# Attention over two query chunks at once, with the normalisation moved from the projection into the attention stage

### What does this kernel compute?

```python
scores = jnp.einsum('bqhd,bkhd->bhqk', qh, kh) / np.float32(np.sqrt(hd))
bias = rel_table[_rel_bucket(n)]
scores = scores + jnp.transpose(bias, (2, 0, 1))[None]
attn = jax.nn.softmax(scores, axis=-1)
ctxv = jnp.einsum('bhqk,bkhd->bqhd', attn, vh).reshape(Bb, n, hid)
attn_out = ctxv @ w_out + b_out
x = x + g_msa[:, None, :] * attn_out
```

### What does the change do?

Two query chunks (a half) advance together: step `t` is now key tile `t % HALF // 2` of chunk `t // HALF * 2 + t % 2`, with `HALF` = 32. The two chunks of a half fill the four quarters of `av` and `sums`, so copies to `cx` and `sx` come twice for a pair. The row sums of a half go to DRAM, come back spread over all partitions (`rc`), are inverted by VectorE, go to DRAM again and come back broadcast (`ix`); GpSimd multiplies, ScalarE makes the upper part, GpSimd the lower, and both parts are stored. Fixed steps say where each engine does this in its program. SyncE's program for a pair is in a new order. In `unit`, the reduction writes its unused output back to PSUM. The projection loads the parts and has no inverse, no addition, no multiplication and no split.

```diff
+        def tile(t):
+            return t // HALF * 2 + t % 2, t % HALF // 2
-        TAKE_AT = {(c + 1) * QB + 2: c for c in range(NQC - 1)}
+        INVERT_AT, SCALE_AT, UPPER_AT, LOWER_AT = 14, 22, 28, 30
 # SyncE
+            def invert(n, h):
+                sp.wait_ge(sum_taken, n * 2 + h + 1 + START)
+                sp.dma_start(g["sums"][bass.ds(n * 2 + h, 1), :, :].rearrange("o i s -> (o i) s"), sx[0:P:HD, :]).then_inc(sx_out, 16)
+                sp.wait_ge(sx_out, n * 32 + (16 * h + 16) + START)
+                sp.dma_start(rc[:, h, :], g["sums"][bass.ds(n * 2 + h, 1), :, :].rearrange("o i (j x) -> (o i j) x", x=4 * CH // P)).then_inc(rc_in, 16)
+            def spread(n, h):
+                sp.wait_ge(rc_done, n * 2 + h + 1 + START)
+                sp.dma_start(g["inverse"][bass.ds(n * 2 + h, 1), :, :].rearrange("o i (j x) -> (o i j) x", x=4 * CH // P), rc[:, h, :]).then_inc(rc_out, 16)
+                sp.wait_ge(rc_out, n * 32 + (16 * h + 16) + START)
+                sp.wait_ge(scaled, n * 2 + h + START)
+                for i in range(4):
+                    sp.dma_start(ix[HD * i:HD * i + HD, :], g["inverse"][bass.ds(n * 2 + h, 1), i, :].to_broadcast([HD, CH])).then_inc(ix_in, 16)
             def pair(n, u, ahead, last):
                 if ahead:
                     sp.wait_ge(av_mm, n * DUOS + A0 + START)
                     load(n + 2, (u + 2) % SETS)
-                for qc in range(NQC):
-                    if qc == NQC - 1 and not last:
-                        maxima(n + 1, (u + 1) % SETS)
-                    store(n, qc)
+                if begun:
+                    store(n - 1, 0)
+                    invert(n - 1, 1)
+                    spread(n - 1, 1)
+                    store(n - 1, 1)
+                invert(n, 0)
+                spread(n, 0)
+                if not last:
+                    maxima(n + 1, (u + 1) % SETS)
 # ScalarE: take_products at steps 2 and HALF + 2, take_sums at 4 and HALF + 4
+            def upper(n, h):
+                act.activation(cx_hi[:, :], cx[:, h, :], ACT.Copy).then_inc(cx_hi_done, 1)
 # VectorE
-                    dve.wait_ge(unit_max, n * UNITS + (e - 1 + U0) + START)
-                    dve.tensor_tensor_reduce(out=trash[:, e % 2, :], in0=scores, in1=wide[:, u, a, at:at + CH],
+                    dve.tensor_tensor_reduce(out=scores, in0=scores, in1=wide[:, u, a, at:at + CH],
+            def invert(n, h):
+                dve.wait_ge(rc_in, n * 32 + (16 * h + 16) + START)
+                dve.reciprocal(rc[:, h, :], rc[:, h, :]).then_inc(rc_done, 1)
             def pair(n, u):
                 for i, (t, (kind, x, y)) in enumerate(turns(n)):
+                    if (kind, y) == ("score", 0) and t == INVERT_AT and begun:
+                        invert(n - 1, 1)
+                    if (kind, y) == ("score", 0) and t == HALF + INVERT_AT:
+                        invert(n, 0)
 # GpSimd
+            def scale(n, h):
+                pool.tensor_tensor(cx[:, h, :], cx[:, h, :], ix[:, :], ALU.mult).then_inc(scaled, 1)
+            def lower(n, h):
+                pool.tensor_tensor(cx_lo[:, :], cx[:, h, :], f32(cx_hi[:, :]), ALU.subtract).then_inc(cx_lo_done, 1)
 # projection
-                for part, dst in zip(g["ctx_t"], (c, c_odd)):
+                for part, dst in ((g["ctx_hi"], c_hi), (g["ctx_lo"], c_lo)):
-            def load_inverse(n, s):
-                for h in range(HB):
-                    ...
-            def divide(n, s):
-                dve.tensor_tensor(c[:, s, :, :], c[:, s, :, :], c_odd[:, s, :, :], ALU.add).then_inc(c_sum_done, 1)
-                dve.tensor_tensor(c[:, s, :, :], c[:, s, :, :], inv[:, s, :, :], ALU.mult).then_inc(c_done, 1)
-                act.activation(c_hi[:, s, :, :], c[:, s, :, :], ACT.Copy).then_inc(c_hi_done, 1)
-                pool.tensor_tensor(c_lo[:, s, :, :], c[:, s, :, :], f32(c_hi[:, s, :, :]), ALU.subtract).then_inc(c_lo_done, 1)
```

More of the change, by code:

```diff
@@ L970, in attention @@
         QUADS = STEP // 4
-        QD, QQ = QB // 2, QB // 4
+        HALF = STEP // 2
+        QD, QQ = HALF // 2, HALF // 4
         ADDED = 4
@@ L981, in attention @@
         cx = sb("cx", [P, 2, CH])
-        sx = sb("sx", [P, 2, CH])
+        sx = sb("sx", [P, CH])
+        ix = sb("ix", [P, CH])
+        cx_hi, cx_lo = sb("cx_hi", [P, CH], F32R), sb("cx_lo", [P, CH], F32R)
+        rc = sb("rc", [P, 2, 4 * CH // P])
         here = pe_ring[:, 0:2, :, :].rearrange("p r a s -> p (r a s)")
-        trash = sb("trash", [P, 2, CH])
         mx = sb("mx", [P, 2 * QB, NCH])
@@ L1012, in attention @@
         sum_taken = sem("sum_taken")
-        cx_out = [sem(f"cx_out{i}") for i in range(2)]
-        sx_out = [sem(f"sx_out{i}") for i in range(2)]
-        E0, A0, Q0, U0 = BANKS, RING // 2 - 1, ADDED // 2 - 1, BANKS
+        sx_out = sem("sx_out")
+        rc_in = sem("rc_in")
+        rc_done = sem("rc_done")
+        rc_out = sem("rc_out")
+        ix_in = sem("ix_in")
+        scaled = sem("scaled")
+        cx_hi_done = sem("cx_hi_done")
+        cx_lo_done = sem("cx_lo_done")
+        cx_out = sem("cx_out")
+        E0, A0, Q0, U0 = BANKS, RING // 2, ADDED // 2 - 1, BANKS
         held = sem("held4")
@@ L1018, in attention @@
         block = ctx.enter_context(nc.Block())
+        def tile(t):
+            return t // HALF * 2 + t % 2, t % HALF // 2
         def segment(t):
-            qc, kt = t // QB, t % QB
+            qc, kt = tile(t)
             lo, hi = max(kt - 1, 4 * qc), min(kt + 1, 4 * qc + 3)
@@ L1085, in maxima @@
                         sp.dma_start(row[:, j], f32(src[SQ * j:SQ * j + SQ, :])).then_inc(m_in, 16)
[L1087 to L1092, removed]
-                for i in range(4):
-                    sp.dma_start(g["sums"][i // 2][bass.ds(n * 2 + i % 2, 1), qc * CH:(qc + 1) * CH],
-                                 sx[HD * i:HD * i + 1, qc % 2, :]).then_inc(sx_out[qc % 2], 16)
+            def invert(n, h):
[3 more added lines that the diff above has]
+                sp.dma_start(rc[:, h, :], g["sums"][bass.ds(n * 2 + h, 1), :, :].rearrange("o i (j x) -> (o i j) x", x=4 * CH // P)).then_inc(rc_in, 16)
@@ new lines, in store @@
+            def store(n, h):
+                sp.wait_ge(cx_lo_done, n * 2 + h + 1 + START)
+                for part, src in ((g["ctx_hi"], cx_hi), (g["ctx_lo"], cx_lo)):
+                    for j in range(2):
+                        qc = 2 * h + j
+                        sp.dma_start(part[bass.ds(n // PB, 1), bass.ds((n % PB) * (2 * HD), 2 * HD), qc * CH:(qc + 1) * CH]
+                                     .rearrange("o p s -> p (o s)"), f32(src[2 * HD * j:2 * HD * (j + 1), :])).then_inc(cx_out, 16)
@@ L1097, in pair @@
             def pair(n, u, ahead, last):
+                begun = not isinstance(n, int) or n > 0
                 if ahead:
@@ L1109, in _ @@
             maxima(0, 0)
+            pair(0, 0, True, False)
             with sp.Fori(0, LOOPS) as i:
-                for u in range(SETS):
-                    pair(i * SETS + u, u, True, False)
-            for n in range(LOOPS * SETS, PAIRS):
+                for j in range(SETS):
+                    pair(i * SETS + (j + 1), (j + 1) % SETS, True, False)
+            for n in range(LOOPS * SETS + 1, PAIRS):
                 pair(n, n % SETS, n + 2 < PAIRS, n == PAIRS - 1)
[L1115 to L1118, removed]
+            store(PAIRS - 1, 0)
+            invert(PAIRS - 1, 1)
+            spread(PAIRS - 1, 1)
+            store(PAIRS - 1, 1)
+            sp.wait_ge(cx_out, 128 * PAIRS + START)
         @block.tensor
@@ L1144, in product @@
             def product(n, u, d):
-                qc, kd = d // QD, d % QD
+                h, kd = d // QD, d % QD
                 if kd == 0:
-                    pe.wait_ge(av_taken, n * NQC + qc + START)
+                    pe.wait_ge(av_taken, n * 2 + h + START)
                 pe.wait_ge(exp_done, n * (2 * STEP) + (4 * d + 4 + E0) + START)
@@ L1150, in product @@
                     t, a = 2 * d + i // 2, i % 2
-                    mm = pe.matmul(av[HD * i:HD * i + HD, :], v[:, u, t % QB, HD * a:HD * a + HD],
+                    mm = pe.matmul(av[HD * i:HD * i + HD, :], v[:, u, kd, HD * a:HD * a + HD],
                                    pe_ring[:, t % RING, a, :], start=kd == 0, stop=kd == QD - 1)
@@ L1155, in total @@
             def total(n, f):
-                qc, kf = f // QQ, f % QQ
+                h, kf = f // QQ, f % QQ
                 if kf == 0:
-                    pe.wait_ge(sum_taken, n * NQC + qc + START)
+                    pe.wait_ge(sum_taken, n * 2 + h + START)
                 pe.wait_ge(added, n * DUOS + (2 * f + 2 + A0) + START)
@@ L1208, in _, with take_products, take_sums @@
         def _(act):
[L1209 to L1217, removed]
+            def take_products(n, h):
+                if not isinstance(n, int) or n > 0:
+                    act.wait_ge(cx_lo_done, n * 2 + (h - 1) + START)
```

(137 more changed lines are left out.)

9 lines of the change are left out of this document (removed).

### What did one profiled run look like?

One profiled execution on the slowest core, in us unless ns is written; L12 is line 12 of the kernel. 1 busy time (PEld: TensorE's weight loads), 2 busy tenths in 40 slices (PEclk: granted clock), 3 DMA queues, 4 the chain that ended last, 5 costly groups with the idle time before them and its releaser, 6 DMA issues. The chain is left out here.

```text
span 3986.8 us, 61413 instructions
## 1 busy us (share of the span) xinstructions
PE 3622.1 (91%) x17724; PEld 2269.8 (57%) x17724; DVE 2333.3 (59%) x4632; ACT 1502.7 (38%) x2628; POOL 1978.1 (50%) x977
## 2 busy tenths in 40 slices
PE   6789989499889999999999999999995769999998
PEld 3677777377634444444444444444432558888877
DVE  3353553434488888888888888888843842222222
ACT  2111111122106666566666666666673121211111
POOL 1334344234206666666666666666674633333333
PEclk8899999799959999999999999999997889999999
DMA  6432122344532222212222211222005930000000
GB/s 236 135 105 84 64 100 69 109 175 171 194 80 59 60 63 60 47 31 54 62 60 60 63 41 32 60 62 60 9 15 165 298 114 32 32 32 32 32 32 32
DMA packets 178954, 320.80 MB, mean 80 GB/s; under 512 B 53795, under 2 KB 70339, under 8 KB 168775
## 3 DMA queue, kind: packets, MB, share of 16 engines
q1 hardware_dynamic: 170437, 311.39, 27.2%
q10 hardware_dynamic: 8256, 6.29, 0.7%
HBM read 219.44 MB, written 103.95 MB: 81 GB/s over the span
## 5 line engine op out<-in xcount | busy, mean ns | idle before, releaser
L1327 POOL TENSOR_TENSOR probs<-probs 128x1024 f32<-128x1024 f32 x512 | 1221.0, 2386 | 737.5 <-ACT probs L1230 737.2
L1230 ACT ACTIVATE probs<-ps 128x512 f32<-128x512 f32 x2048 | 1102.1, 601 | 677.2 <-PE ps L1141 450.1
L1268 DVE TENSOR_REDUCE mx<-ps 128x1 f32<-128x512 f32 x1344 | 872.4, 684 | 134.9 <-PE ps L1136 133.5
L1136 PE MATMUL ps<-k,q 126*128 126x512 f32 x2048 | 802.3, 427 | 41.1 <-DMA v<-v_d 32.4
L1141 PE MATMUL ps<-q,k 128*128 128x512 f32 x2048 | 801.5, 425 | 9.3 <-issue 6.3
L1141 PEld LDWEIGHTS ps<-q,k 128*128 128x128 f32 x2048 | 372.1, 189 | 519.1 <-DVE mx L1268 198.7
L1151 PE MATMUL ps<-probs,v 128*32 128x512 f32 x4096 | 546.6, 606 | 26.3 <-ACT cx L1212 24.1
L1263 DVE CUSTOM_DVE_ANT_0 trash<-ps,wide 128x512 f32<-128x512 f32 x704 | 472.4, 685 | 70.2 <-PE ps L1136 63.1
L1136 PEld LDWEIGHTS ps<-k,q 126*128 126x128 f32 x2048 | 398.6, 196 | 183.8 <-DVE mx L1263 39.8
L1835 POOL TENSOR_TENSOR u_lo<-u,u_hi 128x512 fp32r<-128x512 f32 x128 | 175.9, 1376 | 447.6 <-DVE u_hi L1785 447.6
L1289 DVE TENSOR_TENSOR ps<-ps,wt 128x256 f32<-128x256 f32 (+2 forms) x704 | 276.6, 438 | 177.6 <-PE ps L1141 177.3
(11 more groups left out here) (213 smaller groups left out, 4832.2 us busy)
## 6 DMA issues: line engine op xcount, KB each, us to landing
rb<-ratio_d SPq DMA_DIRECT2D x128, 128.0 KB, 4.1
q<-q_hi_d SPq DMA_DIRECT2D x32, 512.0 KB, 8.3
k<-k_hi_d SPq DMA_DIRECT2D x32, 512.0 KB, 10.9
ctx_t_d<-cx SPq DMA_DIRECT2D x128, 128.0 KB, 2.3
x<-x_d SPq DMA_DIRECT2D x16, 1024.0 KB, 5.7
xk<-in_x_t SPq DMA_DIRECT2D x8, 1024.0 KB, 11.7
xt<-in_x_chunks SPq DMA_DIRECT2D x8, 1024.0 KB, 7.7
y<-in_x_tiles SPq DMA_DIRECT2D x8, 1024.0 KB, 5.5
```

Of the source, the lines that this page charges most:

```text
L1136: pe.matmul(out, q[0:MROW, u, a, qt * P:(qt + 1) * P], k[0:MROW, u, a, kc * CH:(kc + 1) * CH], start=True, stop=True).then_inc(unit_mm, 1)
L1230: act.activation(pe_ring[:, t % RING, a, :], bank(n, u, at["score", t, a]), ACT.Exp).then_inc(exp_done, 1)
L1268: dve.tensor_reduce(out, scores, AX.X, ALU.max).then_inc(unit_max, 1)
L1327: pool.tensor_tensor(pp[:, d % ADDED, :, :], pe_ring[:, 2 * d % RING, :, :], pe_ring[:, (2 * d + 1) % RING, :, :], ALU.add).then_inc(added, 1)
```

### How fast was the old version?

| what | value |
|---|---|
| time, median of 3 runs | 3989.87 us (3988.17 to 3990.7) |
| profiled execution, its own time | 3988.61 us |
| its span | 3986.8 us |
| TensorE busy in the span | 3622.1 us (91%) |
| VectorE, ScalarE, GpSimd busy | 59%, 38%, 50% |
| attention, from its first scores to its last copied sums | about 1200 to 3030 us |
| projection, from the first load it issues to its last matmuls | about 3036 to 3220 us |
| TensorE idle before L1151 that ended with ScalarE's copy of `cx` (L1212), whole kernel | 24.1 us |

### Did it help?

The kernel now needs 3.9% more time.

| what | before | after |
|---|---|---|
| time, median | 3989.02 us of 4 runs | 4140.64 us of 4 runs (4138.53 to 4146.73) |
| ratio after/before | | 1.0386, 95% interval 1.0368 to 1.0404 |
| span of the profiled execution (its own time) | 3986.8 us | 4144.9 us (4146.73 us) |
| TensorE busy, share of the span | 3622.1 us, 91% | 3695.2 us, 89% |
| attention: first scores to last copied sums | 1833.6 us | 2024.0 us |

The change is slower by 152 us. The stages of the two traces, whose spans lie 158 us apart, add up: attention grew by 190 us, what follows it up to the end of the projection shrank by 41 us, and the stages ahead and behind hold the other 9 us.

A forecast was written before the change was run, and what follows sets the result against it. It took TensorE to bound attention, VectorE having little room, and transfers to bound the projection. From 3990 us, 36 us of savings and 169 us of added standing gave about 4123 us, between 4020 and 4180; slower by over 0.2% had chance 0.84.

The forecast's parts named there:

- the forecast's main step: In attention's pairs that load, row sums issued behind the load return about 38 us in; VectorE, waiting from about 25 us, stands.
- The stand of 13 us for each of 13 pairs: In attention, VectorE, and TensorE with it, stands some 13 us for the returned sums in 13 loading pairs: 169 us more.
- The 2 us that the six banks were to hide: In attention, TensorE's six banks hide about 2 us of VectorE's stand; TensorE then restarts at a lower clock.
- The projection's gain: The projection no longer loads the broadcast inverse, some 26 us, and starts about 10 us sooner.
- 26 us for the inverse: In the projection, 1 MB of broadcast inverse for each of eight chunks is not loaded: some 26 us at 322 GB/s.
- 10 us for its earlier start: The projection starts about 10 us sooner.
- attention's longer tail: At attention's end, the last half's chain from sums out to split parts adds about 12 us, by transfers of 2.3 us.
- 12 us from halving the copies out of PSUM: In attention, halved copies give back about half of the 24 us TensorE waits for them: 12 us.
- 36 were forecast: Savings from copies, inverse and earlier start, less the longer tail at attention's end: together about 36 us less.

### Why was the prediction right in its direction, and where its terms missed?

The main cause of the 152 us is that the row sums' trip to DRAM was issued behind the load of the pair after next, while VectorE waits for them at a fixed step of its program. With only SyncE's order turned, the load behind the sums, the kernel took 4009.9 us, 131 us less than the change; with the load left ahead, but VectorE's wait moved from step 14 to step 22 and the scaling and splitting behind it moved along, it took 4011.6 us. That the sums come back late and VectorE stands for them was the forecast's main step, and it holds.

- **The stand of 13 us for each of 13 pairs, 169 us in all.** The count holds, the size doesn't: VectorE stood 106.0 us in 13 pairs, 8.15 us each, and turning the order gave back 131 us, 10 us each. TensorE's idle time in attention fell by 107 us of these, and its matmuls took 24 us less, so about 2 us for each pair was the restart, with the granted clock at 0.50. The term was 38 us too large. In one pair of the changed kernel's trace, whose first scores start at 1716.10, VectorE came to its wait 25 us in, as estimated, but the sums were back 33 us in, not 38: the load's last transfer landed 29 us in where the forecast had 31, and the sums were back 4 us behind it in place of 7. The forecast took them to be queued behind the load's bytes; in the trace SyncE itself stood 15 us at issuing the store between, nearly until the load had landed, and issued the sums only then. The 2 us that the six banks were to hide are not seen: TensorE stood 106.0 us in the same 13 pairs, as long as VectorE.
- **The projection's gain, 26 us for the inverse and 10 us for its earlier start, less 12 us for attention's longer tail.** That makes 24 us; the stretch from the last copied sums to the projection's last matmul shrank by 41 us (184.8 to 143.5). Its matmuls began 31 us behind the sums in place of 40, in spite of the longer tail, and took 112 us in place of 145. The 26 us were worked out at the 322 GB/s of one window; at the 263 GB/s that the kernel before moved over its projection's matmuls (3069 to 3215 us) the inverse's 8.4 MB come to 32 us, as an estimate, near the 33 us measured.
- **12 us from halving the copies out of PSUM.** TensorE's waits for the copied products fell by 21.5 us, from 24.1 to 2.6 us, more than forecast. Attention didn't get shorter by it: with the sums issued ahead of the load and the two small operations named in the next point given to GpSimd it still took 1844.6 us, against 1833.6 us before the change. There TensorE was idle for 18 us less, but the same matmuls took 29 us more at the same granted clock. What stretched them, the new order of the scores or the longer reduction on VectorE, was not tried and stays open.
- **What the sum lacked.** The new order has GpSimd add two chunks' steps in a row (4.7 us) where it added singly with gaps. At the end of each pair's maxima (VectorE splits them into an upper and a lower part, by a cast and a subtraction) VectorE's 128x32 subtraction now fell under such additions and took 2.29 us for 0.193 us; TensorE stood 1.7 us behind it and restarted slowly. With the load behind the sums and these two small operations given to GpSimd, at a place right behind one of its additions, the kernel took 3959.9 us, 50 us less than with the load behind the sums alone. The Trainium skill ("SBUF — State Buffer", Who interferes with whom) says that a VectorE instruction with two SBUF inputs contends with a GpSimd instruction that reads SBUF. This trace agrees (2.29 us, ending with the addition), while the bands' additions, which have one input in PSUM, kept their mean of 438 ns.

The forecast of 4123 us came near 4141 us in part by luck, because misses cancel: 38 us too much for the stand, against 50 us left out and 7 us of savings that didn't come. With both waits removed the savings left over are 29 us (3989.0 to 3959.9) where 36 were forecast; in them the projection gave 17 us more than reckoned, and attention came out 11 us longer where it was to be 12 us shorter. Turned about: the change's own gain is real. Freed of both waits the kernel is 0.65% faster than before (0.9935, interval 0.9919 to 0.9952); the two waits that came with it, 131 and 50 us, are what made it slower.

### What carries over to other kernels?

Where an engine's program waits at a fixed step for a small round trip through DRAM, count what its issuing engine has put ahead of it: issue the small transfer first, or wait later. When work is put in a new order, look again at the short operations of every engine at the stage's ends, as an operation of 0.2 us can come to lie under another engine's long one; that engine's waits don't show it, for it counts as busy. A helper moved to another engine has a deadline of its own: with the maxima's split placed a scaling and two additions later in GpSimd's program the kernel took 63 us more (4023.2 against 3959.9 us).

### What was not expected of the hardware?

- The issue itself can stand: with the load's ten transfers outstanding, SyncE's issue of a 128 KB store took 14.8 to 17.7 us in the 13 pairs that load, where it takes 0.5 us otherwise (median), so everything behind it in SyncE's program waits, even what belongs elsewhere.
- A busy row hides a wait: VectorE's subtraction of 128x32 elements reads as 2.29 us of work, where the kernel before took 0.193 us.
- A stand of 1.7 us had a slow restart behind it: the window 1668 to 1674 us of the run with the load behind the sums shows a granted clock of 0.72 (third last column), and matmuls of 0.62 to 0.80 us where 0.40 us is usual.

```profile
1668.00:1674.00 6.00, 5.31 (x23) 2.35 (x23) 4.99 (x13) 4.24 (x8) 3.62 (x3) 0.72 0.05 7
```

- The reduction with its output in PSUM in place of SBUF took 691 ns (684 ns before, medians), but the accumulator's read behind it 141 ns in place of 83 ns. Over 704 of them that is 46 us more of VectorE's time (7 + 58 ns each). Whether TensorE felt any of it was not tried.
